# One attention tile per TensorE step, values through a DMA, part of the quantiser on ScalarE, and a merged first load

### What is the reference?

```python
# x: (64, 250, 256) float32; 4 frames to a token, 63 tokens; 16 heads of 16
h = concat(frame_sums / counts, fourier_features) @ W.T + b
def attention(x):                         # x = layernorm(h)
    q, k, v = split(x @ w_qkv + b_qkv)
    scores = einsum('bhnd,bhmd->bhnm', q, k) * hd ** -0.5
    keep the 6 highest scores of each row, the others - 1e9
    return (softmax(scores) @ v) @ w_out + b_out
h = h + attention(layernorm(h))
def ffn(x):                               # x = layernorm(h)
    x_int = clip(round(x / scale), -127, 127)
    return (x_int * scale) @ (ternary_weight - 1).T + bias
return h + ffn(layernorm(h))
```

### What does the change do?

It has six parts. Scores and the weighing of values become one TensorE step per tile each, with an inner loop over four groups of 32 rows or columns. The small softmax steps (shift, exponential, sum, logarithm, mask) handle 16 heads at once; the shifted scores, the top eight and the exponential of the transposed scores keep two parts. Values come from two 128-column-wide stationary operands; ScalarE copies them out in one step, and four DMAs per tile bring them from there to the zero-padded layout. Three of the four tiles have the first quantiser step and the last one on ScalarE, and the negative clamp becomes a Relu. The ternary weights and two frame sums go from VectorE to GpSimd. The token weights and the constants arrive in one load, and the query and key weights in two. The lists of steps are new; FILL is zero and no fill step is listed.

```diff
     "pool": """
-        frames:0 frames:1 frames:2 frames:3 hb:0 hb:1 hb:2 hb:3 h2b:0 h2b:1 h2b:2 h2b:3
+        frames:0 frames:1 frames:2 frames:21 frames:3 frames:31 tern:0 hb:0 hb:1 hb:2 hb:3 h2b:0 h2b:1 h2b:2
+        h2b:3
     """,
     "act": """
-        lv1:0 rs1:0 hnT:0 qk:0 lv1:1 qk:01 rs1:1 v:0 s:0 hnT:1 s:01 etop:0 qk:1 lv1:2 ln:0 rs1:2 qk:11
-        etop:01 v:1 lv1:3 hnT:2 ln:01 s:1 rs1:3 s:11 qk:2 lsc:0 qk:21 pT:0 etop:1 v:2 etop:11 hnT:3 s:2 ln:1
-        s:21 qk:3 ln:11 pT:01 qk:31 etop:2 v:3 etop:21 ln:2 s:3 s:31 ln:21 pT:1 oT:0 pT:11 etop:3 pT:2 oT:1
-        etop:31 ln:3 pT:21 ln:31 lv2:0 rq:0 pT:3 pT:31 oT:2 lv2:1 oT:3 rq:1 lv2:2 rq:2 lv2:3 rq:3
+        lsc:0 lv1:0 rs1:0 hnT:0 lv1:1 rs1:1 qk:0 qk:01 hnT:1 v:0 lv1:2 s:0 rs1:2 s:01 qk:1 qk:11 hnT:2 lv1:3
+        etop:0 rs1:3 v:1 s:1 s:11 qk:2 ln:0 hnT:3 qk:21 v:2 etop:1 qk:3 s:2 ln:1 s:21 qk:31 pT:0 pT:01 v:3
+        s:3 s:31 pT:1 etop:2 pT:11 oT:0 ln:2 etop:3 oT:1 ln:3 pT:2 pT:21 pT:3 oT:2 lv2:0 pT:31 rq:0 lv2:1
+        qfa:0 rq:1 oT:3 lv2:2 qfa:1 rq:2 xia:0 qfa:2 xia:1 lv2:3 rq:3 xia:2
     """,
     "dve": """
-        pos:0 frames:01 h:0 st1:0 mv1:0 frames:11 hn:0 h:1 st1:1 mv1:1 frames:21 hn:1 max:0 frames:31 h:2
-        ztop:0 st1:2 cut:0 mv1:2 den:0 max:01 hn:2 h:3 ztop:01 st1:3 shift:0 mv1:3 den:01 cut:01 z:0 ffn:0
-        max:1 hn:3 ztop:1 max:11 shift:01 ztop:11 z:01 cut:1 den:1 cut:11 max:2 den:11 max:21 ztop:2 cut:2
-        ztop:21 shift:1 cut:21 z:1 den:2 shift:11 z:11 den:21 shift:2 max:3 z:2 max:31 ztop:3 shift:21
-        ztop:31 z:21 den:3 cut:3 cut:31 shift:3 h2:0 z:3 den:31 st2:0 shift:31 mv2:0 z:31 h2:1 qf:0 st2:1
-        xi:0 mv2:1 xiT:0 qf:1 h2:2 xi:1 st2:2 h2:3 mv2:2 st2:3 xiT:1 mv2:3 y:0 qf:2 y:1 xi:2 qf:3 xi:3 xiT:2
-        xiT:3 y:2 y:3
+        frames:01 pos:0 scl:0 h:0 st1:0 mv1:0 frames:11 hn:0 h:1 st1:1 mv1:1 hn:1 h:2 st1:2 mv1:2 max:0 hn:2
+        h:3 max:01 st1:3 ztop:0 mv1:3 cut:0 hn:3 den:0 max:1 max:11 shift:0 ztop:1 cut:1 z:0 den:1 z:01
+        max:2 shift:1 max:21 z:1 cut:2 z:11 ztop:2 max:3 max:31 den:2 ztop:3 cut:3 shift:2 den:3 z:2 shift:3
+        z:21 h2:0 z:3 h2:1 z:31 st2:0 st2:1 mv2:0 mv2:1 h2:2 st2:2 xi:0 mv2:2 xi:1 h2:3 st2:3 mv2:3 xi:2 y:0
+        qf:3 y:1 xi:3 y:2 xiT:3 y:3
     """,
     "pe": """
-        warm:0@1 pos:0@0 tok:0@0<pos:0 tok:01@0 tok:1@0<tok:0 hnT:0@1 tok:11@0 qk:0@1 qk:01@0<tok:1 v:0@2
-        s:0@0 tok:2@3 tok:21@3 hnT:1@0<s:0 s:01@4 qk:1@0 tok:3@3<tok:2 qk:11@4<s:01 tok:31@3 v:1@0<qk:1
-        hnT:2@4<qk:11 s:1@2<tok:3 s:11@0<v:1 qk:2@4 qk:21@2<s:1 pT:0@0<s:11 v:2@4<qk:2 hnT:3@2<qk:21
-        s:2@0<pT:0 s:21@4<v:2 qk:3@2 pT:01@4<s:21 qk:31@5 v:3@2<qk:3 pv:0@4<pT:01 s:3@0 s:31@2<v:3 pT:1@5
-        pv:01@4 pT:11@2<s:31 pv:1@5 pT:2@4<pv:0 pv:11@5 proj:0@2 pT:21@5<pv:1 pv:2@4 proj:1@2<proj:0
-        pT:3@5<pT:21 pT:31@3 pv:21@4 pv:3@5 pv:31@5 xiT:0@3 proj:2@4 proj:3@3<xiT:0 xiT:1@4 ff:0@5 ff:1@4
-        xiT:2@4 xiT:3@5 ff:2@4 ff:3@5
+        warm:0@7 pos:0@0 tok:0@0<pos:0 tok:01@0 tok:1@0<tok:0 tok:11@0 hnT:0@1 qk:0@1 qk:01@0<tok:1 hnT:1@2
+        tok:2@1<qk:0 v:0@3 tok:21@1 s:0@4 tok:3@1<tok:2 qk:1@3<v:0 tok:31@1 qk:11@4<s:0 v:1@1<tok:3
+        hnT:2@3<qk:1 s:1@4 qk:2@1<v:1 hnT:3@3 qk:21@4<s:1 v:2@1<qk:2 qk:3@3 s:2@4 qk:31@1<v:2 pT:0@3<qk:3
+        pT:01@4<s:2 v:3@1<qk:31 s:3@4<pT:01 pT:1@1<v:3 pT:11@3 pv:0@4<s:3 pv:1@3 proj:0@4 proj:1@3 pT:2@1
+        pT:21@5 pT:3@1<pT:2 pv:2@5 pT:31@1<pT:3 proj:2@5 pv:3@1 xiT:0@5 proj:3@1 xiT:1@3 ff:0@1<proj:3
+        ff:1@3 xiT:2@5 ff:2@5 xiT:3@3 ff:3@3
...
             load_chunk(0, 0)
+            load_chunk(0, 1)
             sp.dma_start(pos[:, :], w_pos).then_inc(pos_in, 16)
-            load_chunk(0, 1)
+            sp.dma_start(cst[:, :], w_front).then_inc(consts_in, 16)
+            load(1)
             for c in range(CH):
-                sp.dma_start(wtok[:, c, :], w_tok[c * P:(c + 1) * P]).then_inc(tok_w_in[c], 16)
-            sp.dma_start(cst[:, :], consts).then_inc(consts_in, 16)
-            load(1)
-            sp.dma_start(wqk[:, :, :], w_qk.rearrange("(c p) o -> p c o", p=P)).then_inc(qk_w_in, 16)
+                sp.dma_start(wqk[:, c].rearrange("p i o n -> p (i o n)"), w_qk[c]).then_inc(qk_w_in[c], 16)
             sp.dma_start(wv[:, :, :], w_v.rearrange("(c p) o -> p c o", p=P)).then_inc(v_w_in, 16)
             load(2)
...
+            sp.wait_ge(v_cleared, 1)
+            for t in range(T):
+                sp.wait_ge(v_rows_done, t + 1)
+                for b in range(2):
+                    for par in range(2):
+                        sp.dma_start(v[64 * par:64 * par + 64, t, b, par, :, :].rearrange("p d j -> p (d j)"), v_rows[64 * b:64 * b + 64, t, par, :])\
+                            .then_inc(v_done[t], 16)
...
             def copy_v(t, i):
-                if t == 0:
-                    act.wait_ge(v_cleared, 1)
                 act.wait_ge(v_ps, t + 1)
-                for par in range(2):
-                    last = nc.scalar.activation(
-                        v[64 * par:64 * par + 64, t, :, :, par, :].rearrange("p b j d -> p (b j) d"),
-                        in_psum("v", t)[64 * par:64 * par + 64, 0:D].rearrange("p (j d) -> p j d", d=HD), ACT.Copy)
-                last.then_inc(v_done, 1)
+                nc.scalar.activation(v_rows[:, t, :, :].rearrange("p a n -> p (a n)"), in_psum("v", t)[:, 0:D], ACT.Copy)\
+                    .then_inc(v_rows_done, 1)
...
             def exp_top(t, i):
-                act.wait_ge(ztop_done, parts_to(t, i))
-                nc.scalar.activation(etop[:, t, i, :, :], etop[:, t, i, :, :], ACT.Exp, scale=SCALE)\
-                    .then_inc(etop_done, 1)
+                act.wait_ge(ztop_done, t + 1)
+                nc.scalar.activation(etop[:, t], etop[:, t], ACT.Exp, scale=SCALE).then_inc(etop_done, 1)
...
+            def scaled(t, i):
+                act.wait_ge(rq_done, t + 1)
+                nc.scalar.activation(minus_rq[:, t:t + 1], rq[:, t:t + 1], ACT.Copy, scale=-1.0).then_inc(minus_rq_done, 1)
+                act.wait_ge(minus_rq_done, t + 1)
+                nc.scalar.activation(q_shift[:, t:t + 1], mv2[:, t, 0:1], ACT.Identity, bias=act_max[:, :],
+                                     scale=minus_rq[:, t:t + 1]).then_inc(q_shift_done, 1)
+                act.wait_ge(q_shift_done, t + 1)
+                nc.scalar.activation(qf[:, t, :], h2[:, t, :], ACT.Relu, bias=q_shift[:, t:t + 1],
+                                     scale=rq[:, t:t + 1]).then_inc(qf_done[t], 1)
+            def integers(t, i):
+                act.wait_ge(xiT_ps, t + 1)
+                nc.scalar.activation(xiT[:, t, :, :], chunks_in_psum("xiT", t), ACT.Identity, bias=minus_round[:, :])\
+                    .then_inc(xiT_done[t], 1)
...
             def shift_top(t, i):
-                dve.wait_ge(top8_done, parts_to(t, i))
+                dve.wait_ge(top8_done, PARTS * (t + 1))
+                top = top8[:, t].rearrange("p i g n -> p (i g) n")
                 nc.vector.tensor_tensor(
-                    etop[:, t, i, :, :], top8[:, t, i, :, 0:TOP],
-                    top8[:, t, i, :, 0:1].broadcast_to([P, HPP, TOP]), ALU.subtract)\
-                    .then_inc(ztop_done, 1)
+                    etop[:, t].rearrange("p i g n -> p (i g) n"), top[:, :, 0:TOP],
+                    top[:, :, 0:1].broadcast_to([P, HEADS, TOP]), ALU.subtract).then_inc(ztop_done, 1)
...
             def cut_low(t, i):
-                dve.wait_ge(top8_done, parts_to(t, i))
+                dve.wait_ge(top8_done, PARTS * (t + 1))
                 nc.vector.tensor_tensor(
-                    keys(cut, t, i), keys(s, t, i),
-                    top8[:, t, i, :, TOP - 1:TOP].broadcast_to([P, HPP, N]), ALU.is_lt)\
+                    cut[:, t].rearrange("p i g n -> p (i g) n")[:, :, 0:N], s[:, t].rearrange("p i g n -> p (i g) n")[:, :, 0:N],
+                    top8[:, t].rearrange("p i g n -> p (i g) n")[:, :, TOP - 1:TOP].broadcast_to([P, HEADS, N]), ALU.is_lt)\
                     .then_inc(mask_done, 1)
...
-                dve.wait_ge(qf_done, t + 1)
-                nc.vector.tensor_scalar(xi[:, t, :], qf[:, t, :], ACT_MAX, ROUND, ALU.min, ALU.add)\
+                dve.wait_ge(qf_done[t], 1)
+                top = 2 * ACT_MAX if t in by_scalar else ACT_MAX
+                nc.vector.tensor_scalar(xi[:, t, :], qf[:, t, :], top, ROUND, ALU.min, ALU.add)\
                     .then_inc(xi_done, 1)
...
-                until(qk_w_in, 16)
+                until(qk_w_in[c], 16)
                 until(hnT_done, t + 1)
                 for o in range(2):
-                    at = o * D + c * P
                     for ci in range(CH):
-                        last = nc.tensor.matmul(chunks_in_psum("qk", t, c)[:, o, :], wqk[:, ci, at:at + P], hnT[:, t, ci, :],
+                        last = nc.tensor.matmul(chunks_in_psum("qk", t, c)[:, o, :], wqk[:, c, ci, o, :], hnT[:, t, ci, :],
                                                 start=(ci == 0), stop=(ci == CH - 1))
...
```

(83 more changed lines are left out.)

59 lines of the change are left out of this document (30 added, 29 removed).

### What does the profiler show before the change?

The page is one execution under the profiler, slowest core; times in us unless marked ns, Lnnn a source line. Parts: engine busy times, 40 slices in busy tenths (PEclk is TensorE's granted clock), DMA queues, the critical chain, the costliest instruction groups (busy, mean ns, idle before and its releaser), DMA issues.

```text
span 57.1 us, 1407 instructions; the slowest of 8 cores (56.4 to 57.1 us)
## 1 busy us (share of the span) xinstructions
PE 48.0 (84%) x514; PEld 34.9 (61%) x514; DVE 40.0 (70%) x165; ACT 32.2 (56%) x99; POOL 13.0 (23%) x22
## 2 busy tenths in 40 slices
PE   4998760999999969989999999999999999923800
PEld 2323611679877748757976898888778888502200
DVE  1001629434502999999999999999999935999730
ACT  4400072021798529889999899997746696080000
POOL 6853007004650923050000000000007320540000
PEclk9999999999999999999999999999999999999755
DMA  0779999999950000000000000000000000003222
GB/s 0 200 244 178 229 214 276 338 324 305 335 174 24 11 0 0 0 0 11 0 0 11 0 0 0 0 11 0 0 0 0 0 11 0 0 0 122 67 92 92
DMA packets 3443, 4.67 MB, mean 82 GB/s; under 512 B 331, under 2 KB 2028, under 8 KB 3436
## 3 DMA queue, kind: packets, MB, share of 16 engines
q1 hardware_dynamic: 3436, 4.58, 27.6%
HBM read 4.05 MB, written 0.52 MB: 80 GB/s over the span
## 4 chain that ended last, share of the span: by engine, by line
PE 47%; DVE 17%; ACT 11%; DMA 9%; issue 4%; SPq 4%; POOL 2%; DVEq 0%
PE ps L612 13%; DMA X<-in_x 9%; PE ps L652 7%; PE ps L666 5%; PE ps L637 4%; PE ps L676 4%; DVE top L482 4%; PE ps L624 4%; PE ps L595 4%; PE ps L654 3%; ACT v L389 2%; DVE y L550 2%; ACT oT L418 2%; SPq L291 2%; PE ps L602 1%
## 5 line engine op out<-in xcount | busy, mean ns | idle before, releaser
L612 PE MATMUL ps<-hnT,wqk 128*128 128x128 f32 x64 | 10.2, 318 | 0.1
L612 PEld LDWEIGHTS ps<-hnT,wqk 128*128 128x128 f32 x64 | 9.3, 226 | 1.2 <-ACT hnT L369 0.7
L482 DVE MAX8 top<-s 128x8 f32<-128x63 f32 x64 | 8.8, 210 | 1.0 <-ACT s L396 1.0
L595 PE MATMUL ps<-wtok,xsT 128*128 128x256 f32 x16 | 6.8, 538 | 2.8 <-POOL xsT L273 1.8
L323 POOL TENSOR_TENSOR h2b<-h,bias_rows 128x256 f32<-128x256 f32 x4 | 3.4, 844 | 22.2 <-DVE h L520 22.0
L595 PEld LDWEIGHTS ps<-wtok,xsT 128*128 128x128 f32 x16 | 3.5, 253 | 4.9 <-issue 2.6
L378 ACT ACTIVATE k<-ps,bk_par,cst 128x128 f32<-128x128 f32 x16 | 6.4, 457 | 0.0
L652 PE MATMUL ps<-cst,z 128*128 128x128 f32 x32 | 6.4, 285 | 0.0
L654 PE MATMUL ps<-minus_big,cut 128*128 128x128 bf16 x32 | 5.8, 219 | 0.0
L411 ACT ACTIVATE prT<-ps 128x512 f32<-128x512 f32 x8 | 4.8, 601 | 1.8 <-PE ps L654 1.7
L505 DVE TENSOR_TENSOR cut<-s,top 128x504 bf16<-128x504 f32 x8 | 5.6, 713 | 0.0
(11 more groups left out here) (59 smaller groups left out, 77.4 us busy)
## 6 DMA issues: line engine op xcount, KB each, us to landing
X<-in_x SPq DMA_DIRECT2D x8, 256.0 KB, 6.7
wqk<-in_w_qk SPq DMA_DIRECT2D x1, 512.0 KB, 7.0
out<-y SPq DMA_DIRECT2D x4, 128.0 KB, 2.0
wtok<-in_w_tok SPq DMA_DIRECT2D x2, 128.0 KB, 3.9
wv<-in_w_v SPq DMA_DIRECT2D x1, 256.0 KB, 8.0
wo<-in_w_out SPq DMA_DIRECT2D x1, 256.0 KB, 8.5
tern_i<-in_w_ffn SPq DMA_DIRECT2D x1, 256.0 KB, 8.3
bias_rows<-in_b_rows SPq DMA_DIRECT2D x1, 256.0 KB, 8.6
```

Source lines behind the costliest of these rows:

```text
L482: last = nc.vector.max(out=top8[:, t, i, g, :], in_=s[:, t, i, g, 0:N])
L595: nc.tensor.matmul(in_psum("tok", t)[:, 0:D], xsT[:, t, c, :], wtok[:, c, :], start=(c == 0), stop=(c == CH - 1)).then_inc(h_ps, 1)
L612: last = nc.tensor.matmul(chunks_in_psum("qk", t, c)[:, o, :], wqk[:, ci, at:at + P], hnT[:, t, ci, :], start=(ci == 0), stop=(ci == CH - 1))
```

### How long did it take before?

| what | before |
|---|---|
| median of three runs | 59.19 us |
| profiled execution, its own time | 58.87 us |
| its span, slowest core (all cores 56.4 to 57.1) | 57.1 us |
| TensorE busy | 48.0 us, 84% |
| VectorE busy | 40.0 us, 70% |
| ScalarE busy | 32.2 us, 56% |
| GpSimd busy | 13.0 us, 23% |
| chain that ended last: TensorE, VectorE, ScalarE, DMA | 47%, 17%, 11%, 9% |

### What did the forecast say?

The prediction took TensorE and VectorE together to bound the middle, about 26 to 45 us. From 59.2 us it took 1.5 (middle), 0.7 (end) and 0.2 (front), giving 56.8, and chose 57.0 us, range 55.6 to 58.6.

### Faster or slower?

The kernel now needs 2.4% more time.

The changed kernel takes 60.70 us (median of five runs) where the kernel before takes 59.19: 1.024 times as long, 95% interval 1.0185 to 1.0294. That is 1.5 us slower. Every ratio here is taken against executions of the kernel before that were made together with the kernel in question (their medians run from 59.19 to 59.76 us), so kernels are compared by their ratios.

The account below looks back on a forecast made before the run.

Parts of the forecast that it names:

- What bounds the middle, both TensorE and VectorE: From about 26 to 45 us TensorE is busy in nearly every slice and VectorE full, so both must shrink.
- TensorE's savings: In the middle, four groups in turn save 0.2 us per tile for scores and 0.3 for values, 2 us over four tiles.
- Values' products: On TensorE, the products that make the values gain nothing: 1.02 us now, against 1.06 for the projection of the same form.
- VectorE's savings: Frame sums about 1.8 us, merged small steps and mask some 2, quantiser steps 2.4: about 6 of its 40 us.
- 1.5 us in the middle: Gain counted for the middle, as some of TensorE's 2 us returns as waits for a whole tile's softmax.
- The front gains 0.2 us, as the bytes are the same: At the kernel's start, fewer issues save 0.2 us while the bytes loaded stay the same.
- 0.7 us at the end: Gain at the end: VectorE is relieved, but three ScalarE steps stand in a row in place of one.
- The way to the other side: First tile's softmax starts later, TensorE stalls between tiles, strided value reads undo its saving: 59.9 us; chance of slower 0.12.
- Its third part: In the weighing of values, TensorE's work is not shortened because values are read with a stride of eight elements.
- the value DMAs: Transfers of values to their layout, claimed to land long before they are read.

### Why was the prediction wrong?

It said 57.0 us, 2.2 us faster, in a range of 55.6 to 58.6, and faster with a chance of 0.80. The kernel became 1.5 us slower, 60.70 against 59.19.

**The main cause.** The end became longer, the front later, and of the saving in the middle hardly any reached the time. On the latest core of the profiled executions the second tile's scores are copied 1.0 us later (27.20 against 26.19 us), the stretch from there to the end of the last exponential is 0.4 us shorter (20.01 against 20.45), and the stretch from there to the last output is 1.2 us longer (medians 9.40 against 8.23). Together that is 1.8 us, the difference of these two executions (60.70 against 58.87). The end's weight is shown by a pair of kernels with the changed middle and the old front: with the end's lists, banks and engine put back nearly as before, the time fell from 61.25 to 60.15 us, and that stretch from 9.59 to 8.60. With both front and end put back, and whole-tile steps, value DMAs and merged small steps kept, the kernel takes 1.007 times as long as the one before (1.003 to 1.012). This pair also carries 1.0 us of waiting for scale constants that I had placed badly: from the second tile's scores to the third's it is 6.46 us in both and 5.48 in the changed kernel. My estimate without it is 60.15 - 0.98 = 59.2 us, against 59.76 for the kernel before measured with it. No run shows that.

**What bounds the middle, both TensorE and VectorE: right.** From the second tile's first top-eight to the last shifted scores, 17.3 us, TensorE was idle for 0.01 us and VectorE for 0.03, as far as the profile shows, whose ends of matmuls are modelled. The page's slices, nines for both, agree. The Trainium skill's page "Perfetto Trace Analysis", section Optimization Strategy, says to look for the gaps on the engine in question and at what ends them. Before the change there are none to be found here on either engine; after it there are 0.8 us on TensorE and 0.5 on VectorE.

**TensorE's savings: right, sized too low.** Forecast were 0.2 us per tile for scores and 0.3 for the weighing of values. Measured were 0.48 (1.17 to 0.69) and 0.47 (1.14 to 0.67). Values' products rose from 1.02 to 1.13 us, where no change was forecast. The Trainium skill gives in "TensorE: Matmul & The Clock Gate", Part 3, that small matmuls in different groups of rows or columns run at the same time; the trace agrees in direction, 1.17 to 0.69 us with four row groups in turn.

**VectorE's savings: right on the whole.** About 6 us were forecast, and 5.2 left its busy time (40.0 to 34.8).

**"1.5 us in the middle": wrong, 0.4 us came.** This step failed. The time from the second tile's scores to the last exponential fell from 20.45 to 20.01 us. The prediction counted savings over the whole row as if all of them lay on the way to the last exponential. VectorE's row became 4.1 us shorter, but 4.0 of them ahead of the second tile's first top-eight. There a frame sum, the ternary weights and the scale constants had stood, and from there tile 0's first shift and first shifted scores moved behind it. Behind it VectorE lost 0.6 us of work and TensorE 0.9, and the two engines wait for each other instead: VectorE 0.41 us for the third tile's scores, TensorE 0.47 us for the second tile's shifted scores. The prediction had named such waits, but took only 0.5 us off TensorE's 2 us for them.

**"The front gains 0.2 us, as the bytes are the same": wrong, a loss of 0.3 us on the median core and 1.0 on the latest.** The bytes are the same, but the first token product now waits for the whole merged load, and the new lists put a transposition, tokens and a variance of later tiles ahead of the first scores. Together the first top-eight is 3.8 us later, of which 0.3 and 1.0 us remain at the second tile's scores. With the old order of the first tile's steps alone the first top-eight came at 19.13 us, which gives most of it to the order; the second tile's scores then came at 26.22 us on the median core, no earlier, and at 26.84 in place of 27.20 on the latest, and the time was 60.28 us, 1.014 times the kernel before. So work of the first tile's softmax that is done early shortens nothing by itself. With the old order also for the second tile's queries and keys, these came 1.3 us earlier, but the second tile's scores only 0.4, as VectorE waited 1.49 us for the deviation of tile 2, which that list made late. A front that brings the second tile's scores forward on all cores was not built, so what it would give is not shown.

**"0.7 us at the end": wrong sign, and the largest mis-sized term.** It counted VectorE's relief. The end is 1.2 us longer: VectorE waits 2.2 us for ScalarE's quantiser steps, and tile 3's attention output, whose chain ends the kernel, is copied 0.6 us late behind tile 0's step. In the kernel before, the quantiser step put on ScalarE alone made it 2.4 us slower (61.88 us against 59.45). Put back to VectorE alone in the changed kernel it gained nothing (61.68 us, 1.038 times the kernel before), with the end at 9.42. So the engine is not the cause by itself; the arrangement is: tile 0's moments now come after the last shifted scores, the last exponential waits for its bank (in a kernel that gave it a bank of its own and put it ahead of tile 2's output copy, the stretch before it was 19.54 us in place of 20.01), and four quantisers bunch up. Which of these counts how much stays open. The one kernel that moved tile 0's moments forward with the quantiser still on ScalarE took 64.26 us, by an order of mine in which TensorE waited 2.1 us for a late ScalarE step.

**The way to the other side** that was named, a later first softmax and stalls of TensorE, at 59.9 us, was right in part: the first softmax did start later, and TensorE's idle time in the middle rose from 0.01 to 0.8 us. It missed the end and priced the front too low. Its third part, that reading values with a stride would undo the saving, did not come: the weighing took 0.67 us a tile with the stride, though no run took the stride away by itself. As forecast, the value DMAs are not waited for: they land 1.9 us after their issue, and TensorE is idle for 0.1 us in all ahead of the products that read them.

**Open.** Whether the whole-tile steps cost the middle something of their own: with the first top-eight at 19.0 us, VectorE is idle for 2.7 to 2.8 us, but 2.5 of them are the two waits that my lists made or lengthened: 1.5 for the deviation of tile 2, 1.0 for the third tile's scores. Not tried were the old end with the changed front, and halves with the new loop order.

### What carries over to other kernels?

Where two engines are full at once, ask for each saving whether it lies behind the event from which on the rest runs at a fixed length. Here that event was the copy of the second tile's scores: the rest took 20.0 us in the changed kernel and in five variants of it with other fronts, loads or ends, and work taken off ahead of it, or a first softmax that started 2.8 us earlier, changed little. An engine that looks free at the end of a kernel need not be free in the order in which the last tile needs it; a step moved there stands in a fixed list, and whatever of the last tile is behind it waits. When loads are merged or steps made coarser, ask first what the first tile waits for.

### What had not been expected of the hardware

TensorE's granted clock in the front differed. Windows of core 1 (us, then busy us of PE, PEld, DVE, ACT and POOL with instructions, granted clock, DMA share, GB/s), the kernel before, then the changed one:

```profile
12.00:15.00 3.00, 3.00 (x15) 2.74 (x14) 1.72 (x5) 0.77 (x4) 1.18 (x2) 0.50 1.04 331
15.00:18.00 3.00, 2.87 (x39) 2.29 (x39) 0.64 (x2) 2.83 (x10) 1.27 (x3) 0.96 0.61 207
```

```profile
12.00:15.00 3.00, 2.43 (x11) 1.86 (x10) 1.66 (x4) 0.89 (x3) 1.70 (x3) 0.50 1.00 330
15.00:18.00 3.00, 3.00 (x15) 2.91 (x15) 0.31 (x1) 1.73 (x6) 2.77 (x6) 0.51 0.38 124
```

The clock stood at the lower level, 1.2 GHz, until about 15 us before and until about 18 us after the change; TensorE had been idle for 0.57 us of the second kernel's first window here, and for none of the first's. From 15 to 18 us it issued 15 matmuls in place of 39. The moment of the rise differs by core, 13.9 to 15.9 us before and 16.6 to 19.9 us after, and with the old order of the first tile 14.1 to 16.8. The latest rise and the latest first top-eight fall on the same core (core 2 of the changed kernel, 19.9 and 22.96 us), so this is probably a part of why its cores differ by 2.4 us. At the lower level a product of tile 0's queries and keys follows the last after 0.21 us, at the higher after 0.11. The 16 of them took 2.6 to 3.7 us before and 3.5 to 3.8 after, so the later rise is also a part of the later first scores. The Trainium skill's "TensorE: Matmul & The Clock Gate", Part 1, says that the throttled state is the default and that activity releases it. The later rise in the kernel that had the gap agrees.

On ScalarE a 128x256 step took 382 ns as a plain copy, 461 with a bias from memory and 600 with bias and scale from memory, against 407 for the two-operand step on VectorE.
